# A two-layer decoder kernel on one core: the opening reordered, context products moved into attention head slots, later loads issued later

## The chip, the core and the metric

The kernel runs on one core of a Trainium2 chip. A core has a matrix engine (PE, TensorE), a vector engine (DVE, VectorE), an activation engine (ACT, ScalarE), a general engine (POOL, GpSimd) and a synchronising engine (SP, SyncE). Each has its own queue of instructions, worked off in order, and they meet only at semaphores. Transfers are issued from SP's and ACT's queues and run on 16 DMA engines. Matrix results land in a memory called PSUM, here 8 banks of 128 rows by 512 words, and ACT or DVE copy them out. The metric is the device time of one execution in microseconds (us); lower is better.

## What is computed

The reference is a decoder of two layers on x of 4 batches of 256 tokens of width 128, with a second input, the context, of the same shape. Each layer is self-attention, cross-attention and an expert network, each behind a layer norm and added to x. The change touches only the start of layer 0. Cut to that:

```
h = layernorm(x)
q, k, v = h @ wq, h @ wk, h @ wv
q, k = rotary(q), rotary(k)                  # cos/sin of the position, 16 heads of width 8
x = x + softmax(q k^T / sqrt(8)) v           # self-attention "at0", per batch and head
ek, ev = ctx @ Wk, ctx @ Wv                  # layer 0's cross-attention, attention-free form
ek = exp(ek - max over the batches of ek)    # needed only behind at0
```

The context's third product, with layer 1's value weights, is taken with the other two.

## The kernel before

The tokens are 8 tiles of 128; a batch is two tiles, a half is four (two batches). Every engine has one hand-written program, and the order in the queues is the order of the lines.

**Loads.** SP issues x (512 KB, one transfer), w0 (the three projection matrices of layer 0, and row-swapped copies of two for the rotary turn), rope, sel, one_row, and then 20 more loads for later stages with no wait between them (lines 272 to 296). ACT issues ident, ctxT (the context, 512 KB) and wctx (line 517).

**The norm.** DVE takes the statistics of tiles 0 to 3 and then of 4 to 7 (`ln_stats`, line 833), POOL the reciprocal deviations (`rstds`, line 357), DVE normalises (`ln_normalise`, line 843). POOL first clears halfs, mean_w, nmax, vaug and km (lines 348 to 354), and copies sel to selr behind the two `rstds` (line 374).

**PE's opening** (lines 294 to the call of attention, 1294 to 1309): it waits for the context loads, then context products 0 and 1 (`context`, line 1278: one 128-token tile against three matrices, 384 columns), transposes of normalised tiles 0 to 3, context product 2, four projections of the first half (`rotary_projection`, line 1282, 512 columns: k, swapped k, q, swapped q), transposes of tiles 4 to 7, context product 3, and the self-attention values of the first half (`self_values`, line 1287). ACT copies each of them out, in the order of lines 573 to 581; copying a context product out is two instructions (lines 528 and 529), and the next product into the same bank waits for it (`ctx_ev`). Beside that DVE and ACT do the rotary turn of the first half: DVE `rotate` and `rotated_sum`, ACT `rotated` (the rounded part, line 542), DVE `rotated_rest` (the remainder, line 869). The two parts of batch 0 (`at0_lo` at 2) and v_tok copied out (`at0_vev`, line 1495) release `first_stacks` (line 1319): the queries and keys of batch 0, four heads to a group, into banks 6, 7, 4, 5 and 3. `evacuate_first_stacks` (line 546) takes them to qk and km, and the head slots begin.

**Head slots.** Batch b, slot k (`pipelined`, line 251) is one head: PE's scores for the maxima (`max_scores`, line 1347), which may be only two heads ahead of DVE's maximum (line 931); scores for the exponentials of the head seven slots back (`exp_scores`, line 1369), which may be only two ahead of ACT's exponential (line 627). In some slots come transposes of the maxima, the value products (16 matmuls, line 1408), the stacks of the next batch and the head outputs (`token_rows`). In slot 7 the stack of keys waits for ACT's copy of the last queries (line 1340). Work hung into slots with tables (`early`: batch 0 only) includes the projections of the second half and context products 4 to 7, in PE's slots 8, 10, 12 and 14 of batch 0, copied out in ACT's slots 9, 11, 13 and 15, all through bank 7. When all eight are out, DVE takes the maximum over the batches (`context_maxima`, line 876) in batch 1, slot 6.

**SP in the slots.** It copies the padded keys of each group of four heads (`padded_keys`, line 303) and, between them, issues the experts' weights.

Of the kernel before, what the change touches and what calls it, by code (L numbers as in the profile page):

```python
# [10 lines left out]
B, T, D = 4, 256, 128  # L11
H, DH = 16, 8
P = 128
# [43 lines left out]
def decoder_kernel(nc, w, out):  # L57
# [4 lines left out]
    with ctx:  # L62
# [187 lines left out]

        def pipelined(slot, beside={}, early={}):

            for b in range(B + 1):
                for k in range(H):
                    slot(k, b)
                    if b == B and k in beside:
                        beside[k]()
                    if b == 0 and k in early:
                        early[k]()

        def lagging(k, b, lag):
# [7 lines left out]
        def _(sp):  # L269
            def load(name, dst, src):  # L270
                sp.dma_start(dst, src).then_inc(s("ld_" + name), 16)
            load("x", x[:, :, :], w["x"].rearrange("(n p) d -> p n d", p=P))
            load("w0", w0[:, :, :], w["w0"])
            load("rope", rope[:, :, :], w["rope"])
            load("sel", sel, w["sel"])
            load("sel", one_row[:, :], w["one_row"])
            load("l0", wx0[:, :, :], w["wx0"])
            load("l0", wbiasT[:, :, :], w["wbiasT"])
# [9 lines left out]
            load("at1", turn[:, :, :, :], w["turn"])  # L288
            load("xa1", wx1[:, :, :], w["wx1"])
            load("xa1", later[:, :, :], w["later"])  # L290
            load("xa1", mask_i[:, :], w["mask"])
            load("ff1", wg1[:, :, :], w["wg1"])
            load("ff1", bg1[:, :, :], w["bg1"].partition_broadcast(P))
            load("ff1", b1[:, :, :], w["b1"])
            load("ff1", b2[:, :], w["b2"])
            load("ff1", tie1[:, :, :], w["tie1"].partition_broadcast(P))

# [21 lines left out]

            sp.wait_ge(s("const"), 6)  # L320
            padded_keys("at0", lambda n: expert_weights(n - G) if G <= n < G + E0 else None)

# [22 lines left out]
        def _(pool):  # L345
            own = OwnOrder(pool, s("pool_own"))
            pool.sem_inc(s("ff1_pad"), 2)
            pool.memset(halfs[:, :], -0.5).then_inc(s("const"), 1)
            pool.memset(mean_w[:, :], 1.0 / T).then_inc(s("const"), 1)
            pool.memset(nmax[:, :, :, :], 0.0).then_inc(s("const"), 1)  # L350
            pool.memset(vaug[:, :, :, :], 0.0).then_inc(s("const"), 1)
            pool.memset(km[:, :, :].bitcast(f32), 0.0).then_inc(s("const"), 1)
            pool.wait_ge(s("const"), 5)
            pool.memset(vaug[:, :, :, DH:DH + 1], 1.0).then_inc(s("const"), 1)
            pool.wait_ge(s("const"), 6)

# [152 lines left out]
        def _(act):  # L509
# [4 lines left out]
            act.sem_inc(s("ff1_ctev"), 1)  # L514
            for name, dst, src in (("ident", ident[:, :], "ident"), ("ctx", ctxT[:, :], "ctxT"),
                                   ("ctx", wctx[:, :, :], "wctx")):
                act.dma_start(dst, w[src]).then_inc(s("ld_" + name), 16)
# [18 lines left out]
            def raw_projection(n):  # L536
                k = (2, 3, 0, 1)[n]
                act.wait_ge(s("at0_qk"), 4 + n + 1)
                act.activation((rot1[1], rot2[1])[k % 2][:, k // 2, :], ps[:, LATE_BANKS[n], :], ACT.Copy
                               ).then_inc(s("at0_raw"), 1)  # L540
# [31 lines left out]

            context(0, 4)
            context(1, 5)
            evacuate_xnT("at0", 0)
            context(2, 4)
            rotated((s("at0_sum"), 1), 1, slice(0, T), rot1[0][:, 1, 0:T])
            evacuate_xnT("at0", 1)
            rotated((s("at0_sum"), 2), 0, slice(0, T), rot1[0][:, 0, 0:T])
            context(3, 5)  # L580
            self_values(0, 4)
            evacuate_first_stacks("at0")
# [25 lines left out]

            def attention(L, causal, beside, early):
                def slot(k, b):  # L610
# [24 lines left out]
                    if causal and k == 14 and b >= 1:  # L635
# [3 lines left out]

                pipelined(slot, beside, early)  # L640
# [181 lines left out]
        def _(dve):  # L822
# [33 lines left out]
            def rotate(b, a):  # L856

                c = slice(b * T, b * T + T)
                for part_, dst in enumerate((rot1[0], rot2[0])):
                    dve.wait_ge(s("at0_qk"), 2 * (1 - a) + part_ + 1)  # L860
                    v.tensor_tensor(dst[:, a, c], ps[:, 2 * a + part_, c], rope[:, part_, :], ALU.mult
                                    ).then_inc(s("at0_rot"), 1)

# [108 lines left out]

            dve.wait_ge(s("const"), 6)
            dve.wait_ge(s("ld_sel"), 32)
# [292 lines left out]
        def _(pe):  # L1267
# [43 lines left out]
            def attention(L, causal, k_hi, k_lo, batch_ready, before_first, aft_sums=None, beside={}, early={}):  # L1311
                sides = ((qhi[:, 0, :], qlo[:, 0, :]), (k_hi, k_lo))
# [142 lines left out]
                before_first()  # L1455
                pipelined(slot, beside, early)

# [28 lines left out]
            def late_context(n):  # L1486
                if n == 4:
# [15 lines left out]

            aft_sums(1)
            pe.wait_ge(s("ld_l0"), 64)
            pe.wait_ge(s("const"), 6)
            for hf in range(2):
# [367 lines left out]
```

## Time and profile before

| | us |
|---|---|
| median of 3 runs | 496.08 |
| the runs | 494.04 to 496.13 |
| the profiled execution, its span | 492.0 |
| PE busy | 436.6 (89%) |
| DVE busy | 342.3 (70%) |
| ACT busy | 308.7 (63%) |
| POOL busy | 135.5 (28%) |

The span runs from the first instruction to the last of the profiled execution. The three runs were timed from outside and have some 4 us more (496.08 less 492.0), which lie around the span: start and end of the execution. The busy shares are means over stages with different limits; the change works in the first 60 us, so the timeline of that stretch tells more than the page. "Idle before" in a timeline row, with what released the engine, stands in brackets behind it. The start of a matmul row is when it was issued; where an x4 stands behind a row, four instructions of one kind are merged.

### The profile page before, as it was taken

The numbers are of one execution on the slowest core, as the hardware profiler recorded it, in microseconds if no ns is written. First come the engines' busy times: TensorE is split into PE (matmuls) and PEld (weight loads), VectorE is DVE, ScalarE is ACT, GpSimd is POOL, SyncE is SP. The second block draws the span as 40 slices with busy tenths as digits, with TensorE's granted clock in tenths as the row PEclk, the third lists the DMA queues.
The fourth block names the chain that finished last, engine by engine and source line by source line (L and its number), as shares of the span: only waits on it lengthen the run. The fifth ranks groups of instructions, "written<-read, shape, count | busy, mean of one in ns | idle before, by whom it ended". The sixth has DMA issues, their size and how long they took to land.

```text
span 492.0 us, 8264 instructions
## 1 busy us (share of the span) xinstructions
PE 436.6 (89%) x2662; PEld 337.5 (69%) x2662; DVE 342.3 (70%) x977; ACT 308.7 (63%) x605; POOL 135.5 (28%) x207
## 2 busy tenths in 40 slices
PE   1999899978998986689888888999999999999994
PEld 0567677756735875467776656787878787878783
DVE  3476867767699664676876867776768686858563
ACT  1477686632384441346655677778787878787881
POOL 7292300222111100535555412222222222121222
PEclk9999999999998998679999999999999999999998
DMA  8213551000220000011111020102020202020201
GB/s 297 78 31 112 155 144 46 12 1 1 89 84 1 1 1 0 8 25 35 25 33 31 1 87 1 83 5 86 2 86 1 87 0 86 0 86 2 87 0 43
DMA packets 14054, 24.03 MB, mean 49 GB/s; under 512 B 4001, under 2 KB 10785, under 8 KB 12609
## 3 DMA queue, kind: packets, MB, share of 16 engines
q1 hardware_dynamic: 13584, 22.71, 14.1%
q10 hardware_dynamic: 432, 0.85, 0.5%
q8 instruction: 20, 0.33, 0.3%
q14 instruction: 18, 0.14, 0.1%
HBM read 19.29 MB, written 0.59 MB: 40 GB/s over the span
## 4 chain that ended last, share of the span: by engine, by line
PE 36%; issue 8%; DVE 7%; POOL 3%; ACT 2%; POOLq 0%; DVEq 0%
PE ps L1705 5%; PE ps L1707 4%; PE ps L1706 4%; PE ps L1743 4%; PE ps L1742 4%; PE ps L1741 4%; DVE masked L924 2%; POOL xnT L502 2%; PE ps L1408 2%; PE ps L1365 2%; PE ps L1375 1%; PE ps L1682 1%; DVE odif L959 1%; ACT bigr L775 1%; PE ps L1420 1%
## 5 line engine op out<-in xcount | busy, mean ns | idle before, releaser
L1199 DVE TENSOR_TENSOR bigr<-ps,bigr 128x512 fp32r<-128x512 f32 x128 | 86.0, 688 | 51.6 <-ACT ps L776 51.6
L775 ACT ACTIVATE bigr<-ps,b 128x512 fp32r<-128x512 f32 x128 | 89.9, 703 | 32.3 <-PE ps L1707 32.3
L627 ACT ACTIVATE big<-ps 128x512 f32<-128x512 f32 (+1 forms) x128 | 68.9, 549 | 48.0 <-PE ps L1375 46.5
L776 ACT ACTIVATE ps<-ps,b 128x512 f32<-128x512 f32 x128 | 86.8, 678 | 0.0
L502 POOL TENSOR_TENSOR xnT<-xnT,big 128x512 f32<-128x512 f32 x32 | 41.4, 1293 | 148.6 <-DVE big L1207 148.6
L1365 PE MATMUL ps<-bigr,qk 128*128 128x256 f32 (+1 forms) x256 | 62.5, 330 | 6.9 <-DVE nmax L931 2.8
L1705 PE MATMUL ps<-k1hi,w1hi 128*128 128x512 f32 x128 | 52.8, 412 | 2.7 <-DVE bigr L1199 2.3
L931 DVE TENSOR_REDUCE nmax<-ps 128x2 f32<-128x512 f32 x64 | 42.6, 687 | 17.4 <-PE ps L1365 16.8
L1365 PEld LDWEIGHTS ps<-bigr,qk 128*128 128x128 f32 x256 | 40.4, 196 | 20.3 <-issue 11.9
L1741 PE MATMUL ps<-bigr,w2hi 128*128 128x512 f32 x128 | 51.0, 398 | 0.0
L1707 PE MATMUL ps<-k1lo,w1hi 128*128 128x512 f32 x128 | 50.6, 396 | 0.0
L1706 PE MATMUL ps<-k1hi,w1lo 128*128 128x512 f32 x128 | 50.6, 395 | 0.0
L1743 PE MATMUL ps<-bigr,w2hi 128*128 128x512 f32 x128 | 50.5, 395 | 0.0
L1742 PE MATMUL ps<-bigr,w2lo 128*128 128x512 f32 x128 | 50.4, 394 | 0.0
L924 DVE CUSTOM_DVE_ANT_0 masked<-ps,later 128x128 f32<-128x128 f32 (+1 forms) x128 | 39.2, 352 | 15.8 <-PE ps L1365 15.3
L1375 PE MATMUL ps<-qk,bigr 128*128 128x256 f32 (+1 forms) x256 | 48.9, 275 | 0.8 <-ACT big L627 0.8
L1375 PEld LDWEIGHTS ps<-qk,bigr 128*128 128x128 f32 x256 | 39.1, 189 | 2.7 <-ACT big L627 2.4
L478 POOL TENSOR_SCALAR_AFFINE_SELECT big<-big 128x256 f32<-128x256 f32 x64 | 26.4, 420 | 37.5 <-ACT big L627 37.2
L1705 PEld LDWEIGHTS ps<-k1hi,w1hi 128*128 128x128 f32 x128 | 24.1, 188 | 13.0 <-DVE bigr L1199 4.6
L1408 PE MATMUL ps<-big,vaug 128*32 128x256 f32 (+1 forms) x512 | 30.9, 358 | 1.6 <-ACT big L627 0.8
L1707 PEld LDWEIGHTS ps<-k1lo,w1hi 128*128 128x128 f32 x128 | 24.1, 188 | 5.7
L1741 PEld LDWEIGHTS ps<-bigr,w2hi 128*128 128x128 f32 x128 | 24.1, 188 | 5.3
(194 smaller groups left out, 785.0 us busy)
## 6 DMA issues: line engine op xcount, KB each, us to landing
big<-gates SPq DMA_DIRECT2D x8, 1024.0 KB, 4.4
bigr<-qk SPq DMA_DIRECT2D x112, 32.0 KB, 1.9
wi<-in_wi SPq DMA_DIRECT2D x4, 512.0 KB, 4.4
wo<-in_wo SPq DMA_DIRECT2D x4, 512.0 KB, 4.6
big<-in_sel SPq DMA_DIRECT2D x1, 1024.0 KB, 8.7
wo<-in_w SPq DMA_DIRECT2D x1, 1024.0 KB, 4.8
wi<-in_w SPq DMA_DIRECT2D x1, 1024.0 KB, 7.4
x<-in_x SPq DMA_DIRECT2D x1, 512.0 KB, 4.8
```

The costliest lines, as they stand in the source:

```text
L627: act.activation(prob[:, h % 8, c], ps[:, 2 + h % 2, c], ACT.Exp, scale=DH ** -0.5).then_inc(s(L + "_exp"), 1)
L775: act.activation(ghi[:, u % 2, c, :], ps[:, c, :], ACT.Gelu_apprx_tanh, bias=b1[:, u % E1, c:c + 1])
L776: act.activation(ps[:, c, :], ps[:, c, :], ACT.Gelu_apprx_tanh, bias=b1[:, u % E1, c:c + 1]).then_inc(s("ff1_gel"), 1)
L1199: v.tensor_tensor(glo[:, u % 2, c, :], ps[:, c, :], ghi[:, u % 2, c, :].bitcast(f32), ALU.subtract).then_inc(s("ff1_glo"), 1)
L1365: last = pe.matmul(ps[:, h % 2, at:at + seen], qk[:, g, 0, t * P:t * P + P], km[:, h, 0:seen], start=True, stop=True)
L1375: last = pe.matmul(ps[:, 2 + h % 2, at + first:at + T], km[:, h, t * P:t * P + P], qk[:, h // HPG, 0, first:T], start=True, stop=True)
L1705: pe.matmul(ps[:, k, :], w1hi[:, e, f], xhi[:, c], start=True, stop=False)
L1706: pe.matmul(ps[:, k, :], w1lo[:, e, f], xhi[:, c], start=False, stop=False)
L1707: pe.matmul(ps[:, k, :], w1hi[:, e, f], xlo[:, c], start=False, stop=True).then_inc(s("ff1_up"), 1)
L1741: pe.matmul(o, w2hi[:, e, k, :], ghi[:, u % 2, k, :], start=(k == 0), stop=False)
L1742: pe.matmul(o, w2lo[:, e, k, :], ghi[:, u % 2, k, :], start=False, stop=False)
L1743: last = pe.matmul(o, w2hi[:, e, k, :], glo[:, u % 2, k, :], start=False, stop=(k == FC - 1))
```

## The change

- **Loads.** x comes in two transfers, tiles 0 to 3 ahead of w0, tiles 4 to 7 behind it. SP waits for sel and one_row to land before it issues the loads of layer 0 and layer 1's self-attention. The eight loads of layer 1's cross-attention and expert network are issued two at a time between the padded keys of batch 3. ACT issues wctx ahead of ctxT.
- **PE's opening.** No context products. Transposes of tiles 0 to 3, four projections of batch 0 alone (256 columns, banks 2, 3, 0, 1), four of batch 1 (halves of banks 4 and 5), transposes of tiles 4 to 7, the values of the first half into bank 2. The first stacks no longer wait for v_tok to be out; groups 2 and 3, which write banks 4 and 5, wait for DVE's rotary products of batch 1.
- **Head slots.** Context products 0 to 3 take the slots of batch 0 that 4 to 7 had; 4 to 7 go to PE's slots 1, 3, 5, 7 of batch 1 and ACT's slots 2, 4, 6, 8. `context_maxima` goes from slot 6 to slot 10 of batch 1.
- **Clearing.** DVE clears nmax and vaug ahead of its wait for x; POOL clears km in two halves, the second behind the two `rstds` and ahead of the copy of sel.

The diff, cut to its core:

```
@@ sync @@
-            load("x", x[:, :, :], w["x"].rearrange("(n p) d -> p n d", p=P))
+            load("x0", x[:, 0:4, :], w["x"].rearrange("(n p) d -> p n d", p=P)[:, 0:4, :])
             load("w0", w0[:, :, :], w["w0"])
+            load("x1", x[:, 4:8, :], w["x"].rearrange("(n p) d -> p n d", p=P)[:, 4:8, :])
             load("rope", rope[:, :, :], w["rope"])
             load("sel", sel, w["sel"])
             load("sel", one_row[:, :], w["one_row"])
+            sp.wait_ge(s("ld_sel"), 32)
             load("l0", wx0[:, :, :], w["wx0"])
...
-            load("xa1", wx1[:, :, :], w["wx1"])       # and seven more of "xa1" and "ff1"
...
+                elif n == G + E0:
+                    load("xa1", wx1[:, :, :], w["wx1"])
+                    load("xa1", later[:, :, :], w["later"])
...
@@ gpsimd @@
-            pool.memset(nmax[:, :, :, :], 0.0).then_inc(s("const"), 1)
-            pool.memset(vaug[:, :, :, :], 0.0).then_inc(s("const"), 1)
-            pool.memset(km[:, :, :].bitcast(f32), 0.0).then_inc(s("const"), 1)
+            pool.memset(km[:, 0:H // 2, :].bitcast(f32), 0.0).then_inc(s("const"), 1)
...
             for hf in range(2):
                 rstds("at0", hf)
+            pool.memset(km[:, H // 2:H, :].bitcast(f32), 0.0).then_inc(s("const"), 1)
+            pool.wait_ge(s("const"), 5)
             pool.wait_ge(s("ld_sel"), 32)
@@ scalar @@
-            context(0, 4)
-            context(1, 5)
             evacuate_xnT("at0", 0)
-            context(2, 4)
             rotated((s("at0_sum"), 1), 1, slice(0, T), rot1[0][:, 1, 0:T])
             evacuate_xnT("at0", 1)
             rotated((s("at0_sum"), 2), 0, slice(0, T), rot1[0][:, 0, 0:T])
-            context(3, 5)
-            self_values(0, 4)
+            self_values(0, 2)
             evacuate_first_stacks("at0")
...
-                                     9: lambda: context(4, 7), 11: lambda: context(5, 7), 12: rotated_late,
-                                     13: lambda: context(6, 7), 15: lambda: context(7, 7)})
+                                     9: lambda: context(0, 7), 11: lambda: context(1, 7), 12: rotated_late,
+                                     13: lambda: context(2, 7), 15: lambda: context(3, 7)},
+                      {2: lambda: context(4, 7), 4: lambda: context(5, 7), 6: lambda: context(6, 7),
+                       8: lambda: context(7, 7)})
@@ vector @@
-            dve.wait_ge(s("ld_x"), 16)
+            v.memset(nmax[:, :, :, :], 0.0).then_inc(s("const"), 1)
+            own.step(v.memset(vaug[:, :, :, :], 0.0))
+            v.memset(vaug[:, :, :, DH:DH + 1], 1.0).then_inc(s("const"), 1)
+            dve.wait_ge(s("ld_x0"), 16)
             ln_stats("at0", 0)
+            dve.wait_ge(s("ld_x1"), 16)
             ln_stats("at0", 1)
             ln_normalise("at0", 0)
...
-                    dve.wait_ge(s("at0_qk"), 2 * (1 - a) + part_ + 1)
-                    v.tensor_tensor(dst[:, a, c], ps[:, 2 * a + part_, c], rope[:, part_, :], ALU.mult
+                    dve.wait_ge(s("at0_qk"), 4 + 2 * (1 - a) + 2 if b else 2 * (1 - a) + part_ + 1)
+                    source = ps[:, 5 - a, part_ * T:part_ * T + T] if b else ps[:, 2 * a + part_, 0:T]
...
-                    if b == 1 and not causal and k == 6:
+                    if b == 1 and not causal and k == 10:
                         context_maxima()
@@ tensor @@
+            def first_projection(b, n, bank, at):
+                pe.matmul(ps[:, bank, at:at + T], w0[:, (2, 3, 0, 1)[n], :], xnT[:, b * T:b * T + T],
+                          start=True, stop=True).then_inc(s("at0_qk"), 1)
...
-            pe.wait_ge(s("ld_ctx"), 32)
-            context(0, 4)
-            context(1, 5)
             pe.wait_ge(s("ld_ident"), 16)
             transpose_xn("at0", 0)
-            pe.wait_ge(s("ctx_ev"), 1)
-            context(2, 4)
             pe.wait_ge(s("ld_w0"), 16)
             pe.wait_ge(s("ln_xnT"), ln("at0", 2) + 1)
-            for n, k in enumerate((2, 3, 0, 1)):
-                rotary_projection(0, n, k)
+            for n, bank in enumerate((2, 3, 0, 1)):
+                first_projection(0, n, bank, 0)
+            for n in range(4):
+                first_projection(1, n, 4 + n // 2, n % 2 * T)
             transpose_xn("at0", 1)
-            pe.wait_ge(s("ctx_ev"), 2)
-            context(3, 5)
-            pe.wait_ge(s("ctx_ev"), 3)
-            self_values(0, 4)
+            pe.wait_ge(s("at0_rot"), 1)
+            self_values(0, 2)
...
+                        if L == "at0" and g >= 2:
+                            pe.wait_ge(s("at0_rot"), 2 * g + 2)
...
-                    pe.wait_ge(s("at0_rot"), 8)
+                    pe.wait_ge(s("at0_vev"), 1)
                     rotary_projection(1, 0, LATE_BANKS[0])
...
-            pe.wait_ge(s("at0_vev"), 1)
-            pe.wait_ge(s("ctx_ev"), NT // 2)
...
-                             6: lambda: late_projections(6), 8: lambda: late_context(4), 10: lambda: late_context(5),
-                             12: lambda: late_context(6), 14: lambda: late_context(7)})
+                             6: lambda: late_projections(6), 8: lambda: late_context(0), 10: lambda: late_context(1),
+                             12: lambda: late_context(2), 14: lambda: late_context(3)},
+                      second={1: lambda: late_context(4), 3: lambda: late_context(5), 5: lambda: late_context(6),
+                              7: lambda: late_context(7)})
```

## Rows read from the trace of the kernel before

**Rows 1.** The page: first line, and TensorE's granted clock in 40 slices

```profile
span 492.0 us, 8264 instructions
...
PEclk9999999999998998679999999999999999999998
```

**Rows 2.** Waits, first 32 us; waiter, awaited, total us, times, longest us

```profile
PE ps L1279 <- DMA wctx<-in_wctx: 10.2, 1, 10.2
```

**Rows 3.** Timeline, norm and sel; start, us, engine, line, operation, count [idle, releaser]

```profile
1.30 0.57 SPq L271 DMA_DIRECT2D w<-in_w  x1
...
6.78 0.84 DVE L838 BATCH_NORM_STATS2 stats<-x 128x6 f32<-128x128 f32 x4
...
7.65 0.38 DVE L841 BATCH_NORM_AGGREGATE mv<-stats 128x2 f32<-128x6 f32 x4
...
8.43 1.11 DVE L846 TENSOR_SCALAR xn<-x,mv,rstd 128x128 f32<-128x128 f32 x4 [0.40 <-POOL rstd L362]
...
11.79 1.89 POOL L374 CAST selr<-big 128x2048 fp32r<-128x2048 f32 x1 [2.07 <-DMA one_row<-in_one_row]
```

**Rows 4.** DMA issues of the page: KB each, us from issue to landing

```profile
w<-in_w SPq DMA_DIRECT2D x1, 320.0 KB, 5.0
```

**Rows 5.** Timeline of the opening, from TensorE's first product to the first stacks

```profile
10.25 2.93 PE L1279 MATMUL ps<-wctx,ctxT 128*128 128x384 f32 x4 [10.25 <-DMA wctx<-in_wctx]
...
12.97 1.06 PE L1275 MATMUL ps<-ident,xn 128*128 128x128 f32 x4
...
14.06 0.60 ACT L522 ACTIVATE xnT<-ps 128x512 f32<-128x512 f32 x1 [0.30 <-PE ps L1275]
...
15.10 4.20 PE L1284 MATMUL ps<-xnT,w 128*128 128x512 f32 x8
...
16.56 0.19 PEld L1284 LDWEIGHTS ps<-xnT,w 128*128 128x128 f32 x1 [0.27 <-issue]
...
19.14 0.60 PE L1275 MATMUL ps<-ident,xn 128*128 128x128 f32 x4
...
20.22 1.05 PE L1290 MATMUL ps<-w,xnT 128*128 128x128 f32 x8
...
20.46 0.42 ACT L544 ACTIVATE bigr<-big 128x256 fp32r<-128x256 f32 x1
...
21.01 0.41 DVE L872 TENSOR_TENSOR bigr<-big,bigr 128x256 fp32r<-128x256 f32 x1
...
21.31 0.60 ACT L533 ACTIVATE v_tok<-ps 128x512 f32<-128x512 f32 x1
...
22.12 0.43 PE L1316 MATMUL ps<-bigr,selr 32*128 32x256 f32 x4 [0.84 <-ACT v_tok L533]
...
22.86 0.47 ACT L548 ACTIVATE qk<-ps,one_row 128x256 fp32r<-128x256 f32 x1 [0.95 <-PE ps L1317]
```

**Rows 6.** Busy time by half batch of 8 slots, batch 0's second half first; granted clock behind POOL

```profile
31.40:41.37 9.97, 9.56 (x68) 7.38 (x69) 5.94 (x11) 7.84 (x20) 7.93 (x8) 1.00 0.28 75
41.37:51.29 9.92, 8.20 (x78) 6.25 (x77) 7.66 (x12) 7.04 (x15) 1.14 (x3) 1.00 0.42 120
51.29:60.45 9.16, 8.97 (x85) 7.22 (x85) 7.23 (x17) 5.80 (x12) 3.32 (x5) 1.00 0.51 153
60.45:69.11 8.66, 8.16 (x77) 6.34 (x77) 6.27 (x11) 7.43 (x14) 0.47 (x2) 1.00 0.40 110
69.11:78.45 9.34, 9.06 (x87) 7.17 (x85) 7.03 (x16) 6.56 (x14) 0.47 (x2) 1.00 0.48 133
```

**Rows 7.** Timeline of batch 0's slots: a context product between two evacuations

```profile
33.50 0.60 ACT L627 ACTIVATE big<-ps 128x512 f32<-128x512 f32 x1 [0.18 <-PE ps L1375]
...
34.60 0.91 PE L1279 MATMUL ps<-wctx,ctxT 128*128 128x384 f32 x2 [0.21 <-ACT v_tok L529]
```

**Rows 8.** Timeline of batches 1 and 2: the maxima, and slot 7's stack

```profile
48.59 1.95 DVE L878 TENSOR_REDUCE ctx_max<-ek_ekv 128x256 f32<-128x1024 f32 x1
...
68.77 0.39 PE L1316 MATMUL ps<-bigr,selr 128*128 128x256 f32 x1 [0.34 <-ACT qk L561]
```

More of the change, by code:

```diff
@@ L249, in stacked, with pipelined @@
             return None
-        def pipelined(slot, beside={}, early={}):
+        def pipelined(slot, beside={}, early={}, second={}):
             for b in range(B + 1):
@@ L259, in pipelined @@
                         early[k]()
+                    if b == 1 and k in second:
+                        second[k]()
         def lagging(k, b, lag):
@@ L288, in _ @@
             load("at1", turn[:, :, :, :], w["turn"])
-            load("xa1", wx1[:, :, :], w["wx1"])
[L290 to L296, printed above, removed]
             def expert_weights(part):
@@ L318, in padded_keys, with beside_keys @@
                     between(n)
-            sp.wait_ge(s("const"), 6)
-            padded_keys("at0", lambda n: expert_weights(n - G) if G <= n < G + E0 else None)
+            sp.wait_ge(s("const"), 5)
+            def beside_keys(n):
+                if G <= n < G + E0:
+                    expert_weights(n - G)
+                elif n == G + E0:
+                    load("xa1", wx1[:, :, :], w["wx1"])
+                    load("xa1", later[:, :, :], w["later"])
+                elif n == G + E0 + 1:
+                    load("xa1", mask_i[:, :], w["mask"])
+                    load("ff1", wg1[:, :, :], w["wg1"])
+                elif n == G + E0 + 2:
+                    load("ff1", bg1[:, :, :], w["bg1"].partition_broadcast(P))
+                    load("ff1", b1[:, :, :], w["b1"])
+                elif n == G + E0 + 3:
+                    load("ff1", b2[:, :], w["b2"])
+                    load("ff1", tie1[:, :, :], w["tie1"].partition_broadcast(P))
+            padded_keys("at0", beside_keys)
             sp.wait_ge(s("we_pe"), E0)
@@ L347, in _ @@
             pool.sem_inc(s("ff1_pad"), 2)
-            pool.memset(halfs[:, :], -0.5).then_inc(s("const"), 1)
+            pool.memset(halfs[:, :], -0.5).then_inc(s("halfs"), 1)
             pool.memset(mean_w[:, :], 1.0 / T).then_inc(s("const"), 1)
-            pool.memset(nmax[:, :, :, :], 0.0).then_inc(s("const"), 1)
-            pool.memset(vaug[:, :, :, :], 0.0).then_inc(s("const"), 1)
-            pool.memset(km[:, :, :].bitcast(f32), 0.0).then_inc(s("const"), 1)
-            pool.wait_ge(s("const"), 5)
-            pool.memset(vaug[:, :, :, DH:DH + 1], 1.0).then_inc(s("const"), 1)
-            pool.wait_ge(s("const"), 6)
+            pool.memset(km[:, 0:H // 2, :].bitcast(f32), 0.0).then_inc(s("const"), 1)
+            pool.wait_ge(s("halfs"), 1)
             def rstds(L, hf):
@@ L514, in _ @@
             act.sem_inc(s("ff1_ctev"), 1)
-            for name, dst, src in (("ident", ident[:, :], "ident"), ("ctx", ctxT[:, :], "ctxT"),
-                                   ("ctx", wctx[:, :, :], "wctx")):
+            for name, dst, src in (("ident", ident[:, :], "ident"), ("ctx", wctx[:, :, :], "wctx"),
+                                   ("ctx", ctxT[:, :], "ctxT")):
                 act.dma_start(dst, w[src]).then_inc(s("ld_" + name), 16)
@@ L537, in raw_projection @@
                 k = (2, 3, 0, 1)[n]
-                act.wait_ge(s("at0_qk"), 4 + n + 1)
+                act.wait_ge(s("at0_qk"), 8 + n + 1)
                 act.activation((rot1[1], rot2[1])[k % 2][:, k // 2, :], ps[:, LATE_BANKS[n], :], ACT.Copy
@@ L607, in evacuate_aft_sums, with attention @@
                 act.activation(ratio[:, c], ps[:, 2 * hf + 1, :], ACT.Copy, scale=0.5).then_inc(s("xa0_dne"), 1)
-            def attention(L, causal, beside, early):
+            def attention(L, causal, beside, early, second={}):
                 def slot(k, b):
@@ L638, in slot @@
                                        ACT.Copy).then_inc(s(L + "_onTev"), 1)
-                pipelined(slot, beside, early)
+                pipelined(slot, beside, early, second)
             attention("at0", False, {}, {0: lambda: raw_projection(0), 3: lambda: raw_projection(1),
                                      4: lambda: raw_projection(2), 5: lambda: raw_projection(3), 6: late_values,
-                                     9: lambda: context(4, 7), 11: lambda: context(5, 7), 12: rotated_late,
-                                     13: lambda: context(6, 7), 15: lambda: context(7, 7)})
+                                     9: lambda: context(0, 7), 11: lambda: context(1, 7), 12: rotated_late,
+                                     13: lambda: context(2, 7), 15: lambda: context(3, 7)},
+                      {2: lambda: context(4, 7), 4: lambda: context(5, 7), 6: lambda: context(6, 7),
+                       8: lambda: context(7, 7)})
             evacuate_aft_sums(1)
@@ L859, in rotate @@
                 for part_, dst in enumerate((rot1[0], rot2[0])):
-                    dve.wait_ge(s("at0_qk"), 2 * (1 - a) + part_ + 1)
-                    v.tensor_tensor(dst[:, a, c], ps[:, 2 * a + part_, c], rope[:, part_, :], ALU.mult
-                                    ).then_inc(s("at0_rot"), 1)
+                    dve.wait_ge(s("at0_qk"), 4 + 2 * (1 - a) + 2 if b else 2 * (1 - a) + part_ + 1)
+                    source = ps[:, 5 - a, part_ * T:part_ * T + T] if b else ps[:, 2 * a + part_, 0:T]
+                    v.tensor_tensor(dst[:, a, c], source, rope[:, part_, :], ALU.mult).then_inc(s("at0_rot"), 1)
             def rotated_sum(n, a):
@@ L971, in attention @@
                 dve.wait_ge(s(L + "_res"), TPB * B + TPB)
-            dve.wait_ge(s("const"), 6)
+            dve.wait_ge(s("const"), 5)
             dve.wait_ge(s("ld_sel"), 32)
@@ L1292, in self_values, with attention @@
                 last.then_inc(s("at0_v"), 1)
-            pe.wait_ge(s("ld_ctx"), 32)
-            context(0, 4)
-            context(1, 5)
             pe.wait_ge(s("ld_ident"), 16)
             transpose_xn("at0", 0)
-            pe.wait_ge(s("ctx_ev"), 1)
-            context(2, 4)
             pe.wait_ge(s("ld_w0"), 16)
             pe.wait_ge(s("ln_xnT"), ln("at0", 2) + 1)
-            for n, k in enumerate((2, 3, 0, 1)):
-                rotary_projection(0, n, k)
+            for n, bank in enumerate((2, 3, 0, 1)):
+                first_projection(0, n, bank, 0)
+            for n in range(4):
+                first_projection(1, n, 4 + n // 2, n % 2 * T)
             transpose_xn("at0", 1)
-            pe.wait_ge(s("ctx_ev"), 2)
-            context(3, 5)
-            pe.wait_ge(s("ctx_ev"), 3)
-            self_values(0, 4)
-            def attention(L, causal, k_hi, k_lo, batch_ready, before_first, aft_sums=None, beside={}, early={}):
+            pe.wait_ge(s("at0_rot"), 1)
+            self_values(0, 2)
+            def attention(L, causal, k_hi, k_lo, batch_ready, before_first, aft_sums=None, beside={}, early={}, second={}):
                 sides = ((qhi[:, 0, :], qlo[:, 0, :]), (k_hi, k_lo))
@@ L1455, in attention @@
                 before_first()
-                pipelined(slot, beside, early)
+                pipelined(slot, beside, early, second)
             def aft_sums(hf):
@@ L1486, in late_context @@
             def late_context(n):
-                if n == 4:
+                if n == 0:
+                    pe.wait_ge(s("ld_ctx"), 32)
                     pe.wait_ge(s("at0_vev"), 2)
@@ L1500, in _ @@
                       early={3: lambda: late_projections(3), 4: lambda: late_projections(4), 5: lambda: late_projections(5),
[L1501 to L1502 removed]
+                             6: lambda: late_projections(6), 8: lambda: late_context(0), 10: lambda: late_context(1),
+                             12: lambda: late_context(2), 14: lambda: late_context(3)},
+                      second={1: lambda: late_context(4), 3: lambda: late_context(5), 5: lambda: late_context(6),
+                              7: lambda: late_context(7)})
             aft_sums(1)
             pe.wait_ge(s("ld_l0"), 64)
[L1506 removed]
+            pe.wait_ge(s("const"), 5)
             for hf in range(2):
```

## The prediction

> **What bounds the kernel now.** I read the waits of the opening first, then its timeline, then the batches of head slots. The page's shares are means and say little here; its first line gives the span that the sum is made against [rows 1].
>
> The wait list says that TensorE does nothing for 10.2 us, because its first instruction needs wctx, the third transfer of ACT's queue [rows 2]. The timeline shows what that holds up. The first half is normalised from 8.43 us [rows 3], but its transposes stand behind two context products and start at 12.97; the projections stand behind a third and start at 15.10; the first stacks start at 22.12, released by ACT's copy of v_tok, which stands behind two more context copies [rows 5]. So the opening is a queue on TensorE, with work in it that nobody needs before the end of this attention.
>
> Then the rate. The page's granted clock reads full from the first slice [rows 1], but durations of one form don't agree with it: four transposes take 1.06 us at 12.97 and 0.60 us at 19.14 [rows 5]. From 16.56 on six passes of a 512-column projection take 0.43 us each (19.14 less 16.56, over 6), which is the full level, 2.4 GHz; before it TensorE ran at the lower, 1.2 GHz. The rise came some 6 us after its first product, through which it had no gap.
>
> In the slots, read by half batches of eight, TensorE is 83 to 97% busy [rows 6]: work put there is mostly paid. The first half of batch 1 is the loosest, 8.20 busy of 9.92 us, but a part of its idle time is the wait for the 1.95 us maximum over the batches [rows 8], which holds DVE; batch 2's first half, without it, takes 8.66 [rows 6].
>
> **The opening after the change.** (1) The load. w0 was issued at 1.30 and landed 5.0 us later, at 6.3, as the second of two transfers of 832 KB [rows 3, 4]. x's second half now ends the same 832 KB, so it lands at about 6.4. The first half lands earlier, but that gains nothing by itself: `ln_normalise` of the first half stands behind `ln_stats` of the second on DVE. Statistics of the second half ran from 6.78 to 8.03 with their aggregates [rows 3]; now 6.45 to 7.7. The reciprocals of the first half are then ready, so normalising starts at 7.7 instead of 8.43.
>
> (2) The start on TensorE. Tiles come every 0.28 us (1.11 over 4), so the transposes run from 8.1, paced by DVE, to 9.4 at the lower level; ACT's copy takes 0.60 [rows 3, 5]. The projections start at 10.2 instead of 15.10.
>
> (3) TensorE's work from there. Eight projections of 256 columns, two passes each, at half of 0.43: 3.43 us. Four transposes at 0.11 (19.14: 0.60 with its tail) make 0.44, eight passes of the values at 0.11 make 0.89 [rows 5]. Together 4.76 us at the full level, twice that at the lower one. With the rise at time R the work ends at F = 10.2 + 4.76 + (R - 10.2)/2. R isn't in the trace. Taking the 6.05 us of before from the first transpose gives 14.2 and F = 17.0; from the first projection 16.25 and F = 18.0. I take the middle, F = 17.5. If no rise comes in the opening, F = 19.7; that is the far end.
>
> The Trainium skill, "TensorE: Matmul & The Clock Gate", Part 1, says of the array's clock that "the default state is throttled, and activity releases the throttle". It speaks against this change, which takes away the products that did the run-up before. By that rule the run-up falls on the projections, F is 18.0 and the gain 3.1; by the middle it is 3.6, and rival (b) is its far end. The trace agrees in so far as the rise came behind work [rows 5].
>
> (4) The stacks. They need both parts of batch 0. ACT turns the second one (`rotated`, 0.42) only behind its copy of the second half's transposes (0.60), whose last matmul now starts 1.0 before F; then DVE takes the remainder (0.41). By the gaps of before (transposes to copy 0.3, copy to next 0.5, rounded part to remainder 0.55 to its start [rows 5]) the remainder ends at F + 0.7 and the stacks start at F + 0.85, not at F. Group 3 also waits for DVE's last two products, at F + 1.4, which costs the first slot up to 0.4; the chain through ACT's evacuation, 0.74 behind the first stack in both, doesn't feel it. I take 0.2. The gain is 22.12 - F - 0.85 - 0.2 = 21.1 - F, so **3.6 us** (1.4 to 5: 5 if R comes two microseconds before the earlier estimate).
>
> **What costs nothing, and its cover.** sel is copied from 11.79 to 13.68, and POOL idles 2.07 us ahead of that [rows 3]; its second clearing, half of km, goes there, and even 4 us of it would be hidden, since the stacks need the copy at 18.3. Past that its cost would be paid in full. DVE's memsets are done while it waits for x; they would cost only if they lasted past 5 us, since `ln_stats` of the second half decides. SP now holds 12 loads until sel is there, some 11.5 us; they are issued by 18, before the first padded keys, and none is read before the end of this attention. The eight deferred loads add about 1 us to SP between groups of padded keys, four slots apart; their readers are in layer 1.
>
> **The price in batch 1.** (5) Batch 0's slots are as before: context products 0 to 3 stand where 4 to 7 stood. Four more now stand in batch 1's slots 1, 3, 5, 7. Each is two passes of 384 columns, 0.65 us of TensorE. The slots' slack takes a part, but the round trip gives some back: product n waits for n - 1 to be copied out, and ACT does that behind an exponential. In batch 0, from the exponential at 33.50 to the next product at 34.60, that is 1.1 us [rows 7]. Walking the slots of batch 1 with these durations: the one in slot 1 costs 0.65; that in slot 3 waits some 0.5 more, since ACT comes late from the head outputs of slot 1; in slot 5 nothing is waited for; in slot 7 ACT copies product 6 ahead of the last queries, for which the key stack waits already today (0.34 us at 68.77 [rows 8]). That walk gives 3.1. From the other side, batch 0's second half took 9.97 with four products, and batch 2's 9.34 with one group of values (1 us) and two sets of output transposes (0.45 each) in their place [rows 6], which makes 2.5 for four. Between the two, nearer the row, I take 2.8 (1.8 if each product loses 0.2 to slack, 4.1 if each pays 0.8 and slot 7 a further 0.9).
>
> (6) The maximum over the batches. In slot 6 it costs 9.92 - 8.66 = 1.26 [rows 6], as a part falls into slot 7's wait. In slot 10 no such wait is there: slot 12's scores need the maximum of head 10, which comes 1.95 us later, so it costs about 1.8. That is 0.55 more (0 to 0.9).
>
> Sum: 3.6 - 2.8 - 0.55 = 0.25 us gained, by terms that are each uncertain by about 1 us. The span would be 491.8; with 4.1 us around it (496.08 less 492.0), **495.8 us**. The profiled execution so lies where the median does.
>
> **Rivals.** (a) Faster. The rise comes by 14, so the gain is 4.4, and the products cost 1.8 with the maximum at no more: 2.6 us, 493.5. For it: TensorE's 1.7 idle us in batch 1's first half. Against it: 1.26 of them are the maximum's. (b) Slower. The rise doesn't come before the stacks: then the gain is 1.4, and with the price of 3.35 the end is 2 us later; the first slots at the lower level (late projection 0.9, scores of four heads 1) make it 3 to 4, 499.5. It decides from R past 19.7. For it: the opening now has two pauses of TensorE, behind the transposes and before the stacks, and the run-up of before is gone. Against it: its work between 10.2 and F has no gap in seven microseconds, and before six were enough. (c) The change doesn't do what it says: x's first half alone lets nothing start earlier, as step 1 holds. If x's second half lands later than w0 did by as much as step 1 gains, 0.7 us, the time is 496.5.
>
> **How the numbers follow.** The forecast has 0.66, (a) 0.18, (b) 0.10, (c) 0.06. The forecast's own range is 494.0 to 497.8. The range for all is 493.4 to 498.0: it takes in (a) and (c) and most of the unknown sizes, and leaves out (b) and the far end of (a). A measurement of this kernel tells 0.5%, 2.5 us, from no change. Faster by more has 0.17, all of it (a); slower by more has 0.11, (b) with a little of the forecast's upper side; the rest, 0.72, is within.
>
> **What would show it.** Step 1: normalising at 7.7. Step 2: projections at 10.2. Step 3: the place where passes of the projections go from 0.43 to 0.21 us is R. Step 4: the first stacks at about 18.3, released by DVE's remainder and not by ACT's copy of v_tok. Step 5: the first half of batch 1 at some 11.5 (8.66 and 2.8) in place of 9.92, now without the maximum, with a wait of the context product for ACT in slot 3 and a longer wait of the key stack in slot 7. Step 6: the second half of batch 1 at 11.0 (9.16 and 1.8) in place of 9.16 [rows 6]. The prediction is wrong if the stacks start before 17 or after 20, if batch 1 as a whole grows by less than 2 or more than 5 us, or if the gain is given back behind batch 1.

## The result, and the profile after

The changed kernel took 498.59 us (median of 9 runs), the kernel before 495.77 in runs beside it: ratio 1.0075, 95% interval 1.0044 to 1.0105. It is slower by 0.75%. The forecast was 495.8, range 493.4 to 498.0; "slower by more than 2.5 us", with a chance of 0.11, came about. The stacks, at 20.51, also lie past the 20 that the prediction had named as a sign of being wrong.

The opening of the kernel after, by its timeline (start, duration, engine, line, operation, count, and in brackets the idle time with its releaser):

```profile
1.83 0.43 SPq L273 DMA_DIRECT2D x<-in_x  x1
...
2.01 0.91 DVE L857 MEMSET nmax<- 128x1024 f32 x1 [2.01 <-issue]
...
9.19 0.87 DVE L846 BATCH_NORM_STATS2 stats<-x 128x6 f32<-128x128 f32 x4 [3.79 <-DMA x<-in_x]
...
10.39 1.08 DVE L854 TENSOR_SCALAR xn<-x,mv,rstd 128x128 f32<-128x128 f32 x4
...
10.85 1.16 PE L1287 MATMUL ps<-ident,xn 128*128 128x128 f32 x4 [10.85 <-DVE xn L854]
...
11.85 1.80 POOL L381 MEMSET bigr<- 128x2048 f32 x1
...
11.93 4.01 DVE L854 TENSOR_SCALAR xn<-x,mv,rstd 128x128 f32<-128x128 f32 x4 [0.46 <-POOL rstd L370]
...
12.78 5.75 PE L1300 MATMUL ps<-xnT,w 128*128 128x256 f32 x16 [0.78 <-ACT xnT L532]
...
13.72 1.89 POOL L384 CAST selr<-big 128x2048 fp32r<-128x2048 f32 x1
...
18.37 0.60 PE L1287 MATMUL ps<-ident,xn 128*128 128x128 f32 x4
...
18.80 1.06 PE L1306 MATMUL ps<-w,xnT 128*128 128x128 f32 x8
...
19.50 0.41 ACT L554 ACTIVATE bigr<-big 128x256 fp32r<-128x256 f32 x1
...
19.94 0.43 DVE L884 TENSOR_TENSOR bigr<-big,bigr 128x256 fp32r<-128x256 f32 x1 [0.87 <-ACT bigr L554]
...
20.51 0.41 PE L1327 MATMUL ps<-bigr,selr 32*128 32x256 f32 x3 [0.65 <-DVE bigr L884]
```

The third row is the one that matters. DVE stands idle for 3.79 us, waiting for x's second half, which was issued at 1.83 and is there only at 9.19. The statistics of that half started at 6.78 before [rows 3]. TensorE then starts its transposes at 10.85 and its projections at 12.78, where they stood at 12.97 and 15.10; the first stacks come at 20.51 instead of 22.12 [rows 5].

Busy time by half batches of eight slots, as in [rows 6]: batch 0's second half, both halves of batch 1, both of batch 2 (window, its length, then PE, PEld, DVE, ACT and POOL busy, granted clock, DMA):

```profile
30.33:40.30 9.97, 9.57 (x69) 7.38 (x70) 5.95 (x11) 7.85 (x20) 7.46 (x7) 1.00 0.25 71
40.30:51.94 11.64, 10.35 (x87) 7.61 (x85) 6.62 (x11) 8.57 (x21) 0.47 (x2) 1.00 0.40 117
51.94:63.46 11.52, 9.50 (x86) 7.30 (x85) 9.44 (x17) 6.35 (x14) 3.92 (x5) 1.00 0.37 112
63.46:72.13 8.67, 8.17 (x78) 6.35 (x78) 6.28 (x11) 7.43 (x14) 0.47 (x2) 1.00 0.47 130
72.13:81.45 9.32, 9.03 (x87) 7.16 (x85) 7.03 (x16) 6.54 (x14) 0.47 (x2) 1.00 0.43 136
```

Set against [rows 6] this gives the account. Batch 0's second half has the same length, and starts 1.07 us sooner (30.33 for 31.40): that is all that is left of the opening's gain. Batch 1 takes 23.16 us (11.64 and 11.52) where it took 19.08 (9.92 and 9.16): 4.08 more. Batch 2 is as before, and starts 3.01 us later (63.46 for 60.45). The medians differ by 2.82.

TensorE's waits in batch 1 after, in the timeline's brackets, and the maximum over the batches on DVE:

```profile
45.30 0.91 PE L1291 MATMUL ps<-wctx,ctxT 128*128 128x384 f32 x2 [0.42 <-ACT v_tok L539]
...
51.27 0.36 PE L1327 MATMUL ps<-bigr,selr 128*128 128x256 f32 x1 [0.87 <-ACT qk L571]
...
55.51 1.95 DVE L890 TENSOR_REDUCE ctx_max<-ek_ekv 128x256 f32<-128x1024 f32 x1
...
58.20 0.47 PE L1378 MATMUL ps<-bigr,qk 128*128 128x256 f32 x2 [1.58 <-DVE nmax L943]
```

The product in slot 3 waits for ACT, the key stack in slot 7 waits 0.87 (it waited 0.34 in batch 2 before, [rows 8]), and slot 12's scores wait for DVE behind the maximum.

The two profiles differ by more than the medians, 496.9 to 492.0 us of span. The execution profiled after took 498.62 us from outside, 1.7 more than its span; by that the one profiled before took some 493.7, and lies 2 us under its median: not the 4 us that was taken to lie around its span. The rest of the difference lies behind batch 2, for the most part where TensorE's clock dips. The granted clock in three stretches of later stages, first before the change:

```profile
145.00:158.00 13.00, 9.97 (x31) 5.69 (x30) 11.95 (x41) 7.49 (x18) 2.32 (x6) 0.87 0.00 1
...
180.00:188.00 8.00, 6.19 (x34) 5.03 (x34) 4.61 (x14) 2.36 (x5) 0.00 (x0) 1.00 0.01 2
287.00:297.00 10.00, 6.57 (x34) 4.38 (x33) 6.94 (x22) 8.25 (x16) 0.91 (x2) 1.00 0.26 107
```

and after:

```profile
147.00:160.00 13.00, 8.91 (x31) 4.93 (x31) 12.60 (x44) 8.39 (x21) 3.23 (x6) 1.00 0.00 1
...
182.00:190.00 8.00, 6.53 (x31) 5.65 (x30) 3.02 (x9) 1.85 (x3) 0.00 (x0) 0.79 0.01 2
292.00:302.00 10.00, 6.81 (x30) 4.49 (x28) 6.58 (x22) 7.73 (x15) 0.55 (x2) 0.83 0.29 107
```

Instructions of ACT that both traces have stand 2.97 us later after the change at 144, 2.33 behind the first stretch, 3.95 behind the second, 4.33 before the third and 5.36 behind it (times of the kernel before). So a dip moves what follows by 0.6 to 1.6 us, and the dips fall in other places in the two profiles; the 0.4 us between the second stretch and the third, and 0.4 that are given back behind the third, are not explained. The start of batch 2 is free of dips, so the experiments are read there first and at the median second.

### The profile page after: what moved, and what is told of

Same layout as the page of the kernel before. It is cut to its first block, busy times and chain, and to the rows that moved or that the text cites. A ratio compares the mean times of both kernels' runs of the same rounds, so it can differ in the third digit from the quotient of the medians.

```text
span 496.9 us, 8284 instructions
## 1 busy us (share of the span) xinstructions
PE 438.4 (88%) x2670; PEld 341.2 (69%) x2670; DVE 347.5 (70%) x980; ACT 308.4 (62%) x605; POOL 134.0 (27%) x205
## 4 chain that ended last, share of the span: by engine, by line
PE 36%; issue 8%; DVE 6%; POOL 3%; ACT 2%; POOLq 0%; DVEq 0%
PE ps L1719 5%; PE ps L1721 4%; PE ps L1720 4%; PE ps L1757 4%; PE ps L1756 4%; PE ps L1755 4%; DVE masked L936 2%; POOL xnT L512 2%; PE ps L1421 2%; PE ps L1378 2%; PE ps L1696 1%; PE ps L1388 1%; DVE odif L971 1%; ACT bigr L783 1%; PE ps L1433 1%
## 5 line engine op out<-in xcount | busy, mean ns | idle before, releaser
L1378 PE MATMUL ps<-bigr,qk 128*128 128x256 f32 (+1 forms) x256 | 63.8, 335 | 7.4 <-DVE nmax L943 3.5
```

The costliest lines, as they stand in the source:

```text
L1378: last = pe.matmul(ps[:, h % 2, at:at + seen], qk[:, g, 0, t * P:t * P + P], km[:, h, 0:seen], start=True, stop=True)
```

## The experiments

Two questions: why x's second half came so late, and what the four context products in batch 1 and the moved maximum cost apart.

**x in one transfer** (all else as changed):

```
-            load("x0", x[:, 0:4, :], w["x"].rearrange("(n p) d -> p n d", p=P)[:, 0:4, :])
+            load("x0", x[:, :, :], w["x"].rearrange("(n p) d -> p n d", p=P))
             load("w0", w0[:, :, :], w["w0"])
-            load("x1", x[:, 4:8, :], w["x"].rearrange("(n p) d -> p n d", p=P)[:, 4:8, :])
...
-            dve.wait_ge(s("ld_x1"), 16)
```

> The changed kernel with x in one transfer of eight tiles ahead of w0, as before the change; all else as changed. In the changed kernel x's second half landed at 9.19 us instead of 6.4, and the first stacks came at 20.51 instead of 18.3. Theory A (x's second half travels in 512-byte packets beside the context's packets of 2 and 4 KB from ACT's queue, and loses against them): the whole x leaves before the context's loads begin, lands at 5.6 as before, normalising starts at about 8.1, projections at 10.6, the first stacks at 18.2 to 19.3, and batch 2's first slot at 61.1 to 62.3 instead of 63.46; the time is 496.3 to 497.5, still not below the kernel before. Rival B (what was late is not x but the norm's chain on DVE and POOL): the statistics of the second half start earlier, but the first stacks stay near 20.5 and the time near 498.6.

```profile
5.40 0.87 DVE L845 BATCH_NORM_STATS2 stats<-x 128x6 f32<-128x128 f32 x4 [1.22 <-DMA x<-in_x]
...
10.67 5.76 PE L1298 MATMUL ps<-xnT,w 128*128 128x256 f32 x16 [0.78 <-ACT xnT L531]
...
18.41 0.41 PE L1325 MATMUL ps<-bigr,selr 32*128 32x256 f32 x3 [0.65 <-DVE bigr L882]
```

x is there at 5.40, the projections start at 10.67, the stacks at 18.41. Batch 2 starts at 61.43. The time was 495.99 against 495.60 before, ratio 1.0023 (0.9991 to 1.0055), just under the 496.3 to 497.5 that were expected: some 2 us of the loss are gone by undoing the split alone. Rival B falls.

**The context's loads behind x** (x in two halves, as changed):

```
+                if name == "ctx" and dst is not None and src == "wctx":
+                    act.wait_ge(s("ld_x1"), 16)
                 act.dma_start(dst, w[src]).then_inc(s("ld_" + name), 16)
```

> The changed kernel with x in two halves as changed, but ACT issues wctx and ctxT only when x's second half has landed. It tells theory A from a second reading of the late landing, rival C (the second half is late because it is the third transfer of SP's queue and waits for w0 and for a fixed cost of its own). A: without the context's packets beside it the second half lands at 5.4 to 6.2, normalising starts at 6.8 to 7.5, the first stacks at 17.3 to 18.5, batch 2's first slot at 60.2 to 61.5, the time is 495.5 to 496.7. C: it lands at 8.5 or later, and the first stacks stay within 0.5 us of 20.5.

```profile
6.14 0.87 DVE L848 BATCH_NORM_STATS2 stats<-x 128x6 f32<-128x128 f32 x4 [0.74 <-DMA x<-in_x]
...
9.73 6.32 PE L1302 MATMUL ps<-xnT,w 128*128 128x256 f32 x16 [0.78 <-ACT xnT L534]
...
18.04 0.41 PE L1329 MATMUL ps<-bigr,selr 32*128 32x256 f32 x3 [0.65 <-DVE bigr L886]
```

The second half, third in SP's queue as in the changed kernel, is there at 6.14 instead of 9.19. Rival C falls: neither its place nor a transfer's fixed cost held it, but the loads that ACT issued. Batch 2 starts at 61.03, and the time is 495.56 against 495.60 before, ratio 0.9992 (0.9973 to 1.0010). This is the opening that the prediction had assumed: batch 0's second half starts at 27.86, 3.54 us sooner than before, for 3.6 forecast. That the time also comes near the forecast gain of 0.25 us is partly luck: batch 1 takes 23.20 us here, 4.12 more than before and not 3.35, and batch 2 starts 0.58 us later than before, not sooner.

**Small packets for the context** (wctx and ctxT laid out so that both go in runs of 512 bytes; nothing else moved):

```
+                if name == "ctx":
+                    n_ = 4 if src == "wctx" else NT
+                    dst = dst if src == "wctx" else dst.rearrange("p (n d) -> p n d", n=n_)
+                    act.dma_start(dst, w[src].rearrange("n p d -> p n d")).then_inc(s("ld_" + name), 16)
+                    continue
                 act.dma_start(dst, w[src]).then_inc(s("ld_" + name), 16)
...
```

> The changed kernel with wctx and ctxT laid out in HBM so that each of the two loads goes in runs of 512 bytes, as x does, instead of 2 and 4 KB; bytes, order and queues are as changed. With the context held back x's second half landed at 6.1 us, in the changed kernel at 9.2 to 9.8. Theory A (it loses by the size of its packets: an engine takes a packet from one queue, then one from the other): with equal packets the two queues share evenly, and it lands at 6.6 to 7.8. Rival D (it loses by the bytes that the context's loads put beside it, whatever their packets): it lands at 8.7 or later.

```profile
8.08 0.87 DVE L851 BATCH_NORM_STATS2 stats<-x 128x6 f32<-128x128 f32 x4 [2.68 <-DMA x<-in_x]
...
19.21 0.41 PE L1332 MATMUL ps<-bigr,selr 32*128 32x256 f32 x3 [0.65 <-DVE bigr L889]
```

8.08 lies between the two bounds, so neither reading is right alone. Three kernels with this opening had 9.19, 9.39 and 9.79 (the changed one, and the two that follow); without the context beside it there was 6.14. So the size of the packets is 1.1 us or a little more of a delay of some 3, by this one execution, and the rest would be the bytes beside it. The split between the two stays uncertain; that the context's loads are the cause doesn't.

**No context products in batch 1**, with the maximum in slot 10 as changed, and in slot 6 as before. Products 4 to 7 and their copies are left out, POOL clears what they would have written:

```
-                      {2: lambda: context(4, 7), 4: lambda: context(5, 7), ...})
+                      {})
...
-                      second={1: lambda: late_context(4), ...})
+                      second={})
...
-                    if b == 1 and not causal and k == 10:
+                    if b == 1 and not causal and k == 6:      # second kernel only
```

> The changed kernel without context products 4 to 7 and without their copies (their part of the result is left out, POOL clears it instead); the maximum over the batches stays in slot 10 of batch 1. Batch 1 took 23.16 us from its first slot to batch 2's, where it took 19.08 before. Theory (the products cost what the walk through the slots gave, some 3.1, and the maximum's move 0.55 to 0.9): batch 1 takes 19.6 to 20.1. Rival (the products hide in the slots' slack, and the move of the maximum is what costs): batch 1 stays above 22.

> As the one without products 4 to 7 (left out), with the maximum over the batches back in slot 6 of batch 1. Theory: batch 1 takes 19.0 to 19.2, as before the change, and the difference to the one with slot 10 is the price of the maximum's move, 0.5 to 0.9. Rival: no difference between slot 6 and slot 10, and the products' price is the whole of the 4.1.

Batch 1 in two halves, with the maximum in slot 10:

```profile
41.62:50.25 8.63, 8.04 (x78) 6.26 (x77) 6.24 (x11) 7.00 (x15) 0.48 (x2) 1.00 0.37 104
50.25:61.49 11.24, 9.21 (x87) 7.14 (x85) 9.45 (x17) 5.95 (x13) 3.93 (x5) 1.00 0.53 156
```

and in slot 6:

```profile
41.21:51.13 9.92, 8.21 (x78) 6.25 (x77) 7.66 (x12) 7.04 (x15) 1.13 (x3) 1.00 0.43 123
51.13:60.28 9.15, 8.96 (x84) 7.22 (x85) 7.23 (x17) 5.79 (x12) 3.33 (x5) 1.00 0.51 150
```

19.87 and 19.07 us. The second equals batch 1 before (19.08). So the maximum's move costs 0.80, and the four products 23.16 - 19.87 = 3.29, that is 0.82 each where TensorE works 0.65: on balance nothing of them hid. Both rivals fall. (The two kernels without products have one execution each; their times, 500.82 and 496.69, say little, since the first had the lower clock for longer.) The length of batch 1 repeats well: 23.16 to 23.21 us in the four traces of kernels with these products and the moved maximum, 19.07 to 19.09 in the four of kernels with neither.

**The same aim from the other end: the kernel before, with the context loaded early.** Until the first tile is normalised, from 8.43 us on in the kernel before, TensorE has no other work, so products that can run by then should be free there.

```
             load("x", x[:, :, :], ...)
+            load("ctx", wctx[:, :, :], w["wctx"])
+            load("ctx", ctxT[:, 0:HALF], w["ctxT"][:, 0:HALF])
             load("w0", w0[:, :, :], w["w0"])
...
+            load("ctx1", ctxT[:, HALF:2 * HALF], w["ctxT"][:, HALF:2 * HALF])   # behind one_row
...
             # ACT issues ident alone; product 4 waits for ld_ctx1
```

> The kernel before the change with one edit: SP loads wctx and the first half of ctxT between x and w0, and the second half of ctxT behind one_row, where ACT issued all of both; TensorE's order stays that of before, with context products 0 to 3 in the opening. It asks for the change's gain from the other end: TensorE idles up to 8.7 us anyway, so products that land by then cost nothing there, and none need go to batch 1. Theory: x lands at 5.6 as before, the context at 6.9 to 7.5 instead of 10.2; two products run before the first normalised tile is transposed; projections start at 11.5 to 12.5 instead of 15.10, first stacks at 18.5 to 19.5 instead of 22.12, batch 2's first slot at 57 to 58 instead of 60.45; 2.5 to 3.5 us faster, 492.2 to 493.2. Rival: w0, rope and sel, now 512 KB later, become what the opening waits for, and the stacks stay near 22; the time is that of before.

```profile
6.49 2.93 PE L1281 MATMUL ps<-wctx,ctxT 128*128 128x384 f32 x4 [6.49 <-DMA ctxT<-in_ctxT]
...
9.21 1.06 PE L1277 MATMUL ps<-ident,xn 128*128 128x128 f32 x4
...
11.25 3.60 PE L1286 MATMUL ps<-xnT,w 128*128 128x512 f32 x8
...
15.77 1.05 PE L1292 MATMUL ps<-w,xnT 128*128 128x128 f32 x8
...
17.66 0.43 PE L1318 MATMUL ps<-bigr,selr 32*128 32x256 f32 x4 [0.84 <-ACT v_tok L535]
```

491.63 against 495.86 us, ratio 0.9914 (0.9882 to 0.9946): faster than both kernels. The first product runs at 6.49 instead of 10.25, the stacks at 17.66 instead of 22.12, batch 2 starts at 56.02 instead of 60.45. That is about 1 us better than expected. Half a microsecond comes from the load (the context was expected at 6.9 to 7.5); the rest, as far as the trace shows, from the clock: the eight passes of the projections run in 14.68 - 11.25 = 3.43 us, all of them at 0.43, so the rise to the full level was there before the first, where the kernel before took 4.04 us for the eight and rose in the second.

**The same, with groups 0 and 1 of the first stacks not waiting for the copy of v_tok:**

```
+                        if L == "at0" and g == 2:
+                            pe.wait_ge(s("at0_vev"), 1)
+                        if L == "at0" and g == 3:
+                            pe.wait_ge(s("ctx_ev"), NT // 2)
...
-            pe.wait_ge(s("at0_vev"), 1)
-            pe.wait_ge(s("ctx_ev"), NT // 2)
```

> As the kernel with the context loaded early, and in addition the first stacks of groups 0 and 1 no longer wait for the copy of v_tok and of the context products, only groups 2 and 3 do, whose banks 4 and 5 those copies free. Theory: the first stacks go as soon as DVE has the remainder, 0.5 us sooner than in the one without this (before: remainder done at 21.4, stacks at 22.12), but ACT evacuates them behind the copy of v_tok, so batch 2's first slot comes 0 to 0.5 us sooner and the time is 0 to 0.5 us less. Rival: ACT's order alone decides, and nothing is gained.

```profile
16.23 1.05 PE L1292 MATMUL ps<-w,xnT 128*128 128x128 f32 x8
...
17.58 0.39 PE L1318 MATMUL ps<-bigr,selr 32*128 32x256 f32 x2 [0.29 <-DVE bigr L874]
```

492.27 us, ratio 0.9919 (0.9891 to 0.9947), not to be told from the 491.63 of the kernel that keeps these waits. In this execution the rise came later, so the values' matmuls start at 16.23 instead of 15.77. From there the stacks come after 1.35 us instead of 1.89 and batch 2 after 40.06 instead of 40.25. The wait was worth 0.5 us in place, 0.2 behind it, and nothing that the times show.

## Why the prediction was wrong

**Step 1 failed**, and it carries most of the miss. It held that x's second half "now ends the same 832 KB, so it lands at about 6.4". The bytes ahead of it on SP's queue are the same; what was left out is the queue beside it. x's rows are 512 bytes, w0's 2560, and wctx and ctxT reach the engines just when the second half's small packets come: between 4 and 5 us the second half started 88 of its 512 packets in the changed kernel, beside 109 of 2 KB, and 470 with the context held back. Before the change all of x's packets had started by 5 us, and all but one of ctxT's started later. The second half landed at 9.19, and with the context held back at 6.14. So normalising started 2.7 us late (10.39 for 7.7) and the projections 2.6 (12.78 for 10.2); F came 2.2 later than forecast, since the clock gave 0.4 of it back (step 3). The Trainium skill has the rule, in "DMA: Bandwidth & Descriptors", section "Queues, rings and completion order": each engine goes round the queues that have work for it, a packet at a time. With equal packets the landing moved from 9.2 or later to 8.08, so the trace agrees in part. Rival (c) named the place of this failure, but with 0.7 us and a chance of 0.06; the slower loads in the same stretch would have given a wider bound: ctxT, issued at 1.61, landed after 6.4 us and wctx, issued at 2.08, after 8.1 in the kernel before.

**Step 2 held**: from the start of normalising to the projections 2.4 us (12.78 less 10.39), 2.5 forecast.

**Step 3 held in its formula.** The sixteen passes from 12.78 to 18.37 take 5.59 us; with 0.43 and 0.21 for a pass that is ten passes at half rate, so R is about 17.0. F = 12.78 + 4.76 + (17.0 - 12.78)/2 = 19.65, and the values started at 18.80 and end 0.89 later, at 19.69. R itself, some 6.1 us behind the first transpose, was nearer to the earlier of the two estimates than to the middle that was taken: 4.2 us behind the first projection where the middle has 5.0, and half of that difference is the 0.4. (Rival (a)'s gain of 4.4 for a rise by 14 is 4.2 by the same formula.)

**Step 4 held in place, not quite in size.** The stacks come 0.82 behind F (0.85 forecast), released by DVE's remainder and not by v_tok. But 21.1 - 19.69 is 1.4, and 1.07 arrived at batch 0's second half. From the stacks to the first slot's scores it took 0.42 us longer than before (1.80 for 1.38), where 0.2 was allowed for group 3, whose stack at 21.08 stands behind DVE's last two products (20.28 and 0.75); another 0.12 went in the first eight slots.

**What was put at nothing cost nothing, though one of it wasn't nothing.** DVE's two memsets of 1024 columns took 0.91 us each, POOL's half of km 1.80; neither ended a wait. But POOL's second clearing and the copy of sel (11.85 to 15.61) ran beside DVE's normalising of the second half, and stretched it, as far as the traces show: the four instructions from 11.93 took 4.01 us, two of them 1.80 and 1.97, where the same four took 1.12 before the change with POOL idle. It stayed hidden because TensorE came to that half's transposes at 18.37, 2.4 us after it was done. The deferred loads left no mark in batch 3 (15.94 us from its first slot to its last, 15.96 before), and with all of these edits in it the kernel with the context held back had the opening that was forecast.

**Step 5 was right in kind and 0.5 us short.** The products cost 3.29; the walk through the slots had given 3.1, with the wait in slot 3 and the longer one in slot 7, both there. I took 2.8 because of a comparison of batch 0 with batch 2, whose different work had to be subtracted by estimates. The walk was the better evidence. **Step 6**: 0.80 where 0.55 was taken and 0.9 allowed; in slot 10 the maximum costs 2.09 us (11.24 for 9.15) where 1.8 was taken.

So 3.6 - 2.8 - 0.55 became 1.07 - 3.29 - 0.80 = -3.02. Of the miss of 3.3, some 2.2 is x's landing (2.6, less the 0.4 that the rise gave back), 0.3 the way from the stacks to batch 0's second half, 0.75 the price in batch 1. The range left the measured time out because step 1 was entered as a number without bounds. Rival (b), slower through a rise that doesn't come, is not what happened: the rise came before the stacks in every kernel here.

The remark that the profiled execution lies where the median does was wrong too, by 2 us; it cancels out of the sum, which is the median before less 0.25.

## What to carry to other kernels

When a load is split, bound the later part's landing by what the other queues put on the same engines in that stretch, not by the bytes ahead of it on its own queue; here 512-byte rows lost more beside rows of 2 and 4 KB (9.19 or later) than beside equal ones (8.08). Work that must be done somewhere is cheapest where its engine idles for another reason: moving its input forward by two transfers brought 4 us here, moving the work itself into full slots cost 4. And where a stage is a chain of engines, walking it instruction by instruction with durations from the trace was good to half a microsecond; the step that was only reasoned about was off by nearly three.

## What the runs showed that was not expected

TensorE's rise to the full level does not stand at a fixed distance from its first work. It came some 6 us behind the first matmul before the change and after it, at most 4.8 us behind with the context early (6.49 to 11.25), and with the context held back about 7.3 us behind (7.80 to some 15.1, where the passes go from 0.43 to 0.21). Nor does one opening fix it: in the two kernels without products in batch 1, whose opening is that of the changed kernel, it came some 7.6 us behind (11.45 to 19.0, and 11.06 to 18.6). By the formula of step 3 the spread from 4.8 to 7.6 is worth some 1.4 us at F. So the 1.07 us that was left of the opening's gain belongs to the executions that were profiled, one of each kernel; in those two kernels batch 0's second half started at 31.65 and 31.25, where it stood at 31.40 before the change.
